# Four gated mixer layers on one core: routing and layernorms placed inside the stages beside them

## The chip, the cores and the metric

The kernel runs on one core of a Trainium2 chip. The metric is the device time of one execution in microseconds (us), as the median of several runs. TensorE (PE) multiplies matrices, VectorE (DVE) and ScalarE (ACT) do the element-wise work, GpSimd (POOL) does some of it and issues the indirect transfers, and SyncE (SP) issues the plain ones.

## What is computed

4096 tokens (16 batches of 256) of 128 features pass four layers, each of the form

```python
xn = layernorm(x)
s = attention_i(xn)
g = silu(ffn_i(xn))
x = x + s * g
```

- Layer 0: causal linear attention with 16 heads of 8 (softplus of q and k, cumulative sums) and a gated feed-forward of 384 hidden features with integer weights.
- Layer 1: q and k are normalised per head and rotated, then causal softmax attention, 16 heads. The feed-forward picks for each token one of 8 experts by the largest affinity to a centroid; `out = xn + alpha * (relu(layernorm(xn) * ln_g[e] + ln_b[e]) @ w1[e] + b1[e]) @ w2[e] + b2[e])`, with the relu around the first product and its bias, and alpha the sigmoid of that affinity.
- Layer 2: latent attention (8 heads that share two latent key and value heads of 32), and 32 experts of 64 hidden features, of which each token's six largest in softmax plus bias are weighted and summed, with a shared expert of 128.
- Layer 3: attention over channels, and 16 experts that each pick the 512 tokens with the highest score.

All is fp32.

## The kernel before

A tile is 128 tokens; there are 32 (`TILES`), held as `x`, `xn`, `s`, `g` and `v` in SBUF, and `xnT`, the transpose of `xn`. A block is four tiles (`BLOCKS` = 8), the unit of a 512-column product. The program is a sequence of stages (`gated_mixers_kernel`, L3257). Each stage opens its own buffers and semaphores (`scope`, L61), writes one instruction list per engine, and ends in a barrier of all engines. Inside a stage the order on each engine is written out by hand: `unrolled_pipeline(steps, n)` (L52) issues in slot t each step for item t minus its lag, and attention stages loop over slots with fixed offsets (`TURN_TOPS_AT`, `SCORE_LAG`, ...). Engines meet only through semaphores.

The stages, in order, with their prefixes: the constants and the load of x (`constants_stage`), layernorm 0 (`n0`), projection and softplus (`p0`), linear attention (`a0`); feed-forward 0 (`f0`: weights unpacked, then `ffn_stage`, L202), layernorm 1 with the residual (`n1`), rotary projection (`p1`, L349), softmax attention (`a1`, L1246), routing of layer 1's experts (`f1r`, L2029), the sorted experts (`f1e`, L2224), layernorm 2 (`n2`); latent attention (`a2`: fold, operands, softmax, L611), routing of layer 2's experts (`f2r`, L2404), the summed experts (`f2e`, L2516); channel attention (`a3`), chosen experts (`f3`) and the last residual.

What the change touches:

- Softmax attention (`a1`) works on groups of four heads, 64 groups and 77 slots. In a slot TensorE computes scores for one group and the row maxima's inputs (`a_top`) for a later one, in two halves; ScalarE takes the Exp, GpSimd masks it (`keep`), VectorE reduces the tops (`reduce_tops`) in two halves, and once per four slots (n = 6, 10, 14, ..., 66) `negate_tops` makes `a_ntop`, which TensorE transposes (`turn_tops`). The latent attention (`a2a`) is the same scheme with 32 groups and 39 slots; its `turn_tops` is in every second slot.
- Routing of layer 1 (`f1r`): VectorE computes token statistics and the normalised tokens (into `v`), TensorE the affinities, VectorE picks the expert and, in a chain of about 20 small operations that each wait for the one before (`link`), the place (`slot`) of each token in a list sorted by expert. GpSimd scatters the 32 tiles to `f_sorted_x` in DRAM. Beside that the experts' w1 is scaled by `ln_g` and its bias corrected by `ln_b`, both written to DRAM (`rows1`), and `g` is filled with xn plus alpha times b2.
- Sorted experts (`f1e`): 24 blocks of 256 sorted tokens. GpSimd gathers per block two sets of weight rows (w1 with bias, w2) into a ring of three buffers; TensorE's order in slot s is `project(s - 1)`, `turn(s)`, `down(s - 2)`; ScalarE copies the transposed tokens (`copy_x(s)`), then applies the Relu (`hidden(s - 1)`); VectorE takes the result, SP stores it; afterwards GpSimd gathers the results back token by token.
- Routing of layer 2 (`f2r`): SP loads router and all expert weights, TensorE computes logits, VectorE a chain over 1024 elements per partition, TensorE transposes the weights `keep`, ScalarE copies them and SP stores them to DRAM as `f2_rows`.
- Summed experts (`f2e`): 17 units (a shared expert and 16 pairs) per block, 136 in all; a unit is a gate and an up product, Silu on ScalarE, the product of the two and the token weight on VectorE, and a down product two slots later. `per_block` steps follow the last unit of a block with lags of 4 (take), 5 (Silu of the output), 6 (residual), 7 (statistics), 8 (root), 9 (normalise), 10 (transpose), 11 (copy) and 13 (next layer's logits).

Of the kernel before, what the change touches and what calls it, by code (L numbers as in the profile page):

```python
# [6 lines left out]
F32 = mybir.dt.float32  # L7
# [7 lines left out]
P = 128  # L15
# [70 lines left out]
def constants_stage(nc, on, dram):  # L86

    ctx, sb, pb, sem = scope(nc)
    with ctx:
        filled, shaped, loaded = sem("c_filled"), sem("c_shaped"), sem("c_loaded")  # L90
        block = ctx.enter_context(nc.Block())

        @block.sync
        def _(sp):
            sp.dma_start(on.x[:, :, :], dram["x"].rearrange("(t p) d -> p t d", p=P)).then_inc(loaded, 16)
            sp.wait_ge(loaded, 16)

        @block.gpsimd
        def _(pool):
# [18 lines left out]
            pool.wait_ge(shaped, 1)  # L118

# [82 lines left out]
def ffn_stage(nc, on, name, chunks, w_sb):  # L202

    ctx, sb, pb, sem = scope(nc)
    with ctx:
        h = [[sb(f"{name}_h{k}_{c}", [P, COLS]) for c in range(chunks)] for k in range(2)]
        silu = [sb(f"{name}_silu{k}", [P, COLS]) for k in range(2)]
        gate_ps = [pb(f"{name}_gate{k}", [P, COLS]) for k in range(2)]
        up_ps = [pb(f"{name}_up{k}", [P, COLS]) for k in range(2)]
        down_ps = [pb(f"{name}_down{k}", [P, TPB, P]) for k in range(2)]  # L210
        s_proj, s_gate_free, s_up_free, s_down, s_down_free = (
            sem(f"{name}_{w}") for w in ("proj", "gatefree", "upfree", "down", "downfree"))
        block = ctx.enter_context(nc.Block())

        def unit(i, k, c):

            return i * chunks + c, (k * chunks + c) % 2

        @block.tensor
        def _(pe):  # L220
            pe.sem_inc(s_down, 2)

            def project(i, k):
                cols = on.xnT[:, bass.ts(i, COLS)]
                for c in range(chunks):
                    n, b = unit(i, k, c)
                    pe.wait_ge(s_gate_free, n + 1)
                    nc.tensor.matmul(gate_ps[b][:, :], w_sb["gate"][:, c, :], cols, start=True, stop=True)
                    pe.wait_ge(s_up_free, n + 1)
                    nc.tensor.matmul(up_ps[b][:, :], w_sb["up"][:, c, :], cols, start=True, stop=True)\  # L230
                        .then_inc(s_proj, 1)
# [1799 lines left out]

# [1343 lines left out]
```

## Time and profile before

| | |
|---|---|
| median of 3 runs | 2318.25 us (2318.18 to 2320.49) |
| profiled execution, its own time | 2321.45 us |
| its span (first to last instruction) | 2319.9 us |
| mean granted TensorE clock | 0.875 |
| PE busy | 1801.5 us (78%) |
| DVE busy | 1191.1 us (51%) |
| ACT busy | 818.7 us (35%) |
| POOL busy | 501.3 us (22%) |

Busy times are of one profiled execution; a line of the profile names the kernel's line, the engine, the operation and output <- input. PEclk is the TensorE clock that was granted in a stretch, 1.00 for 2.4 GHz and 0.50 for 1.2 GHz. An engine's share of the whole span says little here, since the stages have different limits.

### The profile page before, as it was taken

The page shows a single profiled execution, that of the slowest core. Times are in us where ns is not written, and L with a number is a line of the kernel's source. Part 1 is how long each engine was busy: PE and PEld are TensorE (multiplying, and loading weights), DVE is VectorE, ACT ScalarE, POOL GpSimd, SP SyncE. Part 2 cuts the span into 40 slices and gives each one's busy share as a digit, 9 for nine tenths or more (in the row PEclk, how much of TensorE's full clock was granted, in tenths as well). Part 3 has the DMA queues.
Part 4 walks back from the last instruction along what each step waited for, and adds up shares of the span by engine and source line. Part 5 has one row for each costly group of instructions (what it writes and reads, how often), then busy time and mean ns, then how long its engine had stood idle before and what let it go on. Part 6 is the DMA issues. An engine that isn't in the chain of part 4 may idle for free. (4 is left out here: it accounts for less than half of the span.)

```text
span 2319.9 us, 46571 instructions
## 1 busy us (share of the span) xinstructions
PE 1801.5 (78%) x18942; PEld 1282.1 (55%) x18942; DVE 1191.1 (51%) x2617; ACT 818.7 (35%) x1432; POOL 501.3 (22%) x547
## 2 busy tenths in 40 slices
PE   5489864799997687078997699999837887579884
PEld 2367442677775577056775366666526666345552
DVE  5455368577764200524552555555567664463333
ACT  1544224255552033123442222332325565142221
POOL 0122026133330633500000000000001111016883
PEclk9699887599995599588998799999969999689997
DMA  1000000000002355100002232222210000224554
GB/s 43 3 3 3 11 0 4 3 3 2 3 2 93 103 152 147 36 20 2 3 3 60 59 95 92 91 96 92 68 38 2 1 2 2 49 66 109 104 119 103
DMA packets 100086, 109.51 MB, mean 47 GB/s; under 512 B 19880, under 2 KB 67504, under 8 KB 99760
## 3 DMA queue, kind: packets, MB, share of 16 engines
q1 hardware_dynamic: 82736, 80.93, 11.3%
q0 software_dynamic: 17152, 25.75, 5.2%
q8 instruction: 146, 2.39, 0.4%
q14 instruction: 52, 0.43, 0.1%
HBM read 84.87 MB, written 21.77 MB: 46 GB/s over the span
## 5 line engine op out<-in xcount | busy, mean ns | idle before, releaser
L2655 DVE TENSOR_TENSOR f2e_prod<-f2e_upp,f2e_silu 128x512 f32<-128x512 f32 x136 | 94.0, 691 | 172.1 <-PE f2e_upp L2590 159.2
L2600 PEld LDWEIGHTS f2e_downp<-f_down,f2e_h 128*128 128x128 f32 x1088 | 142.6, 191 | 64.8 <-issue 61.9
L2628 ACT ACTIVATE f2e_silu<-f2e_gatep 128x512 f32<-128x512 f32 x136 | 81.2, 597 | 255.1 <-PE f2e_gatep L2586 255.1
L1586 DVE TENSOR_REDUCE a_tops<-a_top 128x6 f32<-128x768 f32 x128 | 122.3, 955 | 71.6 <-PE a_top L1399 71.6
L2586 PE MATMUL f2e_gatep<-xnT_sb,f_gate 128*128 128x512 f32 x272 | 141.7, 603 | 3.1 <-PEq L69 3.1
L2600 PE MATMUL f2e_downp<-f_down,f2e_h 128*128 128x128 f32 x1088 | 143.3, 275 | 0.5 <-DVE f2e_h L2666 0.5
L1475 ACT ACTIVATE a_probs<-a_score 128x768 f32<-128x768 f32 x128 | 103.8, 811 | 112.1 <-PE a_score L1389 112.1
L1714 POOL MEMSET a_one_of<- 128x128 f32 x1 | 0.2, 204 | 649.1 <-POOLq L69 649.1
L2590 PE MATMUL f2e_upp<-xnT_sb,f_up 128*128 128x512 f32 x272 | 139.9, 596 | 0.0
L1533 POOL TENSOR_SCALAR_AFFINE_SELECT a_probs<-a_probs 128x512 f32<-128x512 f32 x128 | 81.2, 635 | 220.0 <-ACT a_probs L1475 220.0
L1363 PE MATMUL a_score<-a_qkT,a_kM 32*128 32x256 f32 x512 | 95.0, 448 | 17.6 <-ACT a_probs L1475 17.5
L885 DVE TENSOR_REDUCE a2a_tops<-a2a_top 128x6 f32<-128x768 f32 x64 | 61.4, 959 | 89.9 <-PE a2a_top L760 65.0
L3071 POOL DMA_INDIRECT f_sums<-f3e_scaled,f3e_given x64 | 100.6, 1572 | 31.0 <-issue 17.4
L197 PE MATMUL n_turned<-ident,xn_sb 128*128 128x128 f32 x96 | 20.2, 361 | 105.0 <-DVE xn_sb L187 105.0
L1375 PE MATMUL a_top<-a_kM,a_qkT 32*128 32x256 f32 x512 | 98.1, 461 | 2.0 <-DVE a_kM L1608 2.0
L3127 ACT ACTIVATE f3e_silu<-f3e_gatep,f3e_w_bias 128x512 f32<-128x512 f32 x64 | 44.0, 687 | 144.1 <-PE f3e_upp L3097 144.1
L3060 POOL DMA_INDIRECT f3e_xg<-f_table,f3e_taken x64 | 61.9, 967 | 126.5 <-DVE f3e_taken L3141 105.9
L2590 PEld LDWEIGHTS f2e_upp<-xnT_sb,f_up 128*128 128x128 f32 x272 | 52.3, 192 | 66.1 <-issue 65.9
L2666 DVE TENSOR_TENSOR f2e_h<-f2e_prod,f2e_weight 128x512 f32<-128x512 f32 x128 | 87.2, 682 | 0.0
L3153 DVE SCALAR_TENSOR_TENSOR f3e_h<-f3e_upp,f3e_w_bias,f3e_silu 128x512 f32<-128x512 f32 x64 | 48.1, 751 | 62.4 <-ACT f3e_silu L3127 62.4
L836 ACT ACTIVATE a2a_probs<-a2a_score 128x768 f32<-128x768 f32 x64 | 51.9, 811 | 79.9 <-PE a2a_score L750 79.9
L1723 POOL TENSOR_TENSOR a_sqk<-a_tk,a_wk 128x1024 f32<-128x1024 f32 x16 | 37.7, 2357 | 194.6 <-ACT a_tk L1987 194.6
(513 smaller groups left out, 4646.1 us busy)
## 6 DMA issues: line engine op xcount, KB each, us to landing
f2e_weight<-f_rows SPq DMA_DIRECT2D x256, 128.0 KB, 2.9
f3e_w_gate<-in_f_gate SPq DMA_DIRECT2D x16, 256.0 KB
f3e_w_up<-in_f_up SPq DMA_DIRECT2D x16, 256.0 KB
f3e_w_down<-in_f_down SPq DMA_DIRECT2D x16, 256.0 KB
f1e_x<-f_sorted_x SPq DMA_DIRECT2D x24, 128.0 KB, 2.4
f_sorted_y<-f1e_y SPq DMA_DIRECT2D x24, 128.0 KB, 1.8
f_w<-in_f_w SPq DMA_DIRECT2D x1, 2048.0 KB, 7.9
f_sorted_x<-xn_sb SPq DMA_DIRECT2D x1, 2048.0 KB
```

The source lines that it names most:

```text
L1363: nc.tensor.matmul(blocks(i)[:, 0:3:2, :], k[r, 0:P], q[r, :], start=True, stop=True)
L1375: nc.tensor.matmul(top_ps[:, c, 0:SEQ], qt[r, P:SEQ], kt[r, :], start=True, stop=True)
L1475: nc.scalar.activation(out, score_ps[:, :, 0:CW].rearrange("p c (a q) -> p c a q", q=P), ACT.Exp, scale=softmax_scale).then_inc(S["exp"], 1)
L1533: nc.gpsimd.affine_select(out=diagonal, in_=diagonal, compare_op=ALU.is_ge, fill=0.0, base=0, pattern=[[0, 4], [1, P]], channel_multiplier ...
L1586: nc.vector.tensor_reduce(tops[:, :, lo:lo + 2].rearrange("p a c -> p c a"), banks.rearrange("p c (a k) -> p c a k", k=P), AX.X, ALU.max)\
L2586: nc.tensor.matmul(gate_ps[n % 2][:, :], w_sb["gate"][:, q, :], cols, start=True, stop=True)\
L2590: nc.tensor.matmul(up_ps[n % 2][:, :], w_sb["up"][:, q, :], cols, start=True, stop=True)\
L2600: ins = nc.tensor.matmul(down_ps[i % 2][:, t, :], h[n % 3][:, t * P:(t + 1) * P], w_sb["down"][:, q, :], start=(q == 0 and t == 0), stop=( ...
L2628: nc.scalar.activation(silu[n % 3][:, :], gate_ps[n % 2][:, :], ACT.Silu).then_inc(S["silu"], 1)
L2655: nc.vector.tensor_tensor(prod[n % 2][:, :], up_ps[n % 2][:, :], silu[n % 3][:, :], ALU.mult)\
L2666: nc.vector.tensor_tensor(h[n % 3][:, :], prod[n % 2][:, :], weight[m % 4][:, :], ALU.mult)\
L3071: nc.gpsimd.indirect_dma_start(out=sums, out_offset=bass.IndirectOffsetOnAxis(ap=given[k][:, c:c + 1], axis=0), in_=scaled[k][:, c, :], in ...
```

## The change

1. Constants, layernorm 0 and projection become one `front_stage`: x arrives in eight loads, and statistics, normalise, transpose, projection, takes and Abs/Exp follow block by block in a written order; then eight times Ln and the last sum (`finish`).
2. `ffn_stage` is dropped. Feed-forward 0 runs through the summed experts' stage, now `summed_units_stage`, with 3 units per block and no token weights (VectorE's product goes directly to `h`), and so takes in the residual, layernorm 1 and, with the same lags, the affinities to layer 1's centroids. `n1` is dropped.
3. The routing stage of layer 1 is dropped. Picking the expert goes into the rotary projection on VectorE (`choose`, batches 1 to 5; two count products on TensorE behind batch 9, the copy of the counts at 12), whose ring of PSUM buffers shrinks from 4 to 3. Token statistics, normalise, the slot arithmetic, the 32 scatters (slots 30 to 61) and the transfers that build the weight rows in DRAM go into the softmax attention. w1 is no longer scaled: the gathered rows carry ln_g and ln_b, and `copy_x` applies them; the rows of w2 carry b2 (640 columns in place of 512), and the take adds it. alpha and `xn + alpha * y` are applied at the end.
4. In the sorted experts the gather of block j waits for the take of block j - 3 in place of its down product.
5. The routing stage of layer 2 is dropped. The router's columns become part of the latent operands' products, the chain goes into the latent attention's slots 1 to 24, Exp into slot 4, transposes and copies into slots 35 and 36, the stores onto SP. Eight of 17 units' weights are loaded into `v` during the latent attention, nine at the start of the experts.

The new main program and the core of the diff:

```diff
-        constants_stage(nc, on, dram)
-        layernorm_stage(nc, on, "n0", on.x, on.xn, on.xnT, False)
-        project_stage(nc, on, "p0", of("a0"), 16)
+        front_stage(nc, on, "p0", dram["x"], of("a0"))
         linear_attention_stage(nc, on, "a0", of("a0"), 16)
-        integer_ffn(nc, on, "f0", of("f0"), 384)
-        layernorm_stage(nc, on, "n1", on.x, on.xn, on.xnT, True)
...
+            choice = centroid_experts(nc, chosen, "f1", of("f1"), 8)
+            integer_ffn(nc, on, "f0", of("f0"), 384, choice)
...
+                rope_project_stage(nc, on, "p1", of("a1"), 16, rstd, shift, choice)
+                softmax_attention_stage(nc, on, "a1", of("a1"), 16, 8 ** -0.5, rstd, shift, choice)
```

`front_stage`, the order on VectorE and on ScalarE, and one step of each:

```diff
+            def take(i):
+                if i == 0:
+                    dve.wait_ge(S["w"], 32)
+                for n in (2 * i, 2 * i + 1):
+                    dve.wait_ge(S["prod"], n + 1)
+                    for j, z in enumerate((on.q, on.k, on.v)):
+                        ins = nc.vector.tensor_tensor(z[:, 2 * n:2 * n + 2, :], prod_ps[n % 2][:, :, j, :],
+                                                      bias[:, j:j + 1, :].broadcast_to([P, 2, D]), ALU.add)
+                    ins.then_inc(S["taken"], 1)
...
+            for i in range(4):
+                statistics(i)
+            shift(0)
+            statistics(4)
+            invert(0)
+            normalise(0)
+            normalise(1)
+            normalise(2)
+            statistics(5)
+            statistics(6)
+            statistics(7)
+            shift(1)
+            normalise(3)
+            take(0)
+            invert(1)
+            for i in range(1, BLOCKS):
+                if i + 3 < BLOCKS:
+                    normalise(i + 3)
+                take(i)
+            for i in range(BLOCKS):
+                finish(i)
...
+            root(0)
+            copy_xT(0)
+            copy_xT(1)
+            copy_xT(2)
+            root(1)
+            for i in range(BLOCKS):
+                if i + 3 < BLOCKS:
+                    copy_xT(i + 3)
+                exps(i)
+            for i in range(BLOCKS):
+                logs(i)
```

Rotary projection, VectorE (`choose` by batch, shortened) and the place in the order:

```diff
+                if b == 1:
+                    nc.vector.tensor_reduce(best[:, :], aff[:, :, :], AX.X, ALU.max).then_inc(C["chain"], 1)
+                elif b == 2:
+                    nc.vector.tensor_tensor(pick[:, :, :], aff[:, :, :], wide_best, ALU.is_equal).then_inc(C["chain"], 1)
...
-            unrolled_pipeline([(scale, 0), (variances, 0), (inverse, 0), (total, 1)], BATCH)
+            unrolled_pipeline([(scale, 0), (variances, 0), (inverse, 0), (choose, 0), (total, 1)], BATCH)
```

Softmax attention, VectorE, ScalarE and GpSimd:

```diff
+                if 1 <= n <= TILES // 2:
+                    for t in (2 * n - 2, 2 * n - 1):
+                        ins = nc.vector.bn_stats(ln_stats[:, t, :], on.xn[:, t, :])
...
+                elif NORM_AT <= n < NORM_AT + TILES // 2:
+                    dve.wait_ge(R["rstd"], 1)
+                    for t in (2 * (n - NORM_AT), 2 * (n - NORM_AT) + 1):
+                        ins = nc.vector.tensor_scalar(token_rows[:, t, :], on.xn[:, t, :], mean_var[:, t, 0:1],
+                                                      ln_rstd[:, t:t + 1], ALU.subtract, ALU.mult)
...
                 if is_group(n, TOP_LAG + 1):
                     reduce_tops(*group_at(n, TOP_LAG + 1), 1)
+                layernorm_step(n)
+                slot_step(n)
                 if batch_at(n, TURN_TOPS_AT) is not None:
                     negate_tops(batch_at(n, TURN_TOPS_AT))
...
+                t = n - SCATTER_AT
+                if 0 <= t < TILES:
...
+                    nc.gpsimd.indirect_dma_start(
+                        out=choice["sorted_x"],
...
+                        in_=token_rows[:, t, :], in_offset=None).then_inc(R["placed"], 16)
```

Sorted experts (GpSimd, ScalarE, VectorE):

```diff
                 if j >= WB:
-                    pool.wait_ge(S["down"], j - WB + 1)
+                    pool.wait_ge(S["y"], j - WB + 1)
...
-                nc.scalar.activation(xT[k][:, :], turn_ps[:, :], ACT.Copy).then_inc(S["xT"], 1)
+                act.wait_ge(w_in[j % WB], (j // WB + 1) * 32)
+                nc.scalar.activation(xT[k][:, :], turn_ps[:, :], ACT.Identity, scale=w1[j % WB][:, LN_COLS:LN_COLS + 1],
+                                     bias=w1[j % WB][:, LN_COLS + 1:LN_COLS + 2]).then_inc(S["xT"], 1)
...
-                nc.vector.tensor_copy(y[k][:, :, :], down_ps[k][:, :, :]).then_inc(S["y"], 1)
+                b2 = w2[j % WB][:, chunks * D:chunks * D + D].unsqueeze(1).broadcast_to([P, RT, D])
+                nc.vector.tensor_tensor(y[k][:, :, :], down_ps[k][:, :, :], b2, ALU.add).then_inc(S["y"], 1)
```

Latent attention (VectorE's order, SyncE) and the summed units:

```diff
                 if is_group(n, 1):
                     reduce_tops(*group_at(n, 1), 1)
+                route_step(n)
...
+            sp.wait_ge(S["exp"], 2 * NG * KEYS_DONE)
+            for dst, src in route["early"]:
+                sp.dma_start(dst, src).then_inc(R["early"], 16)
...
+            if rows is not None:
+                load(1, 1)
+                load(2, 0)
+                for q in late:
+                    load_late(q)
...
+                if rows is None:
+                    if n >= 3:
+                        dve.wait_ge(S["down"], n - 2)
+                    nc.vector.tensor_tensor(h[n % 3][:, :], up_ps[n % 2][:, :], silu[n % 3][:, :], ALU.mult)\
+                        .then_inc(S["h"], 1)
+                    return
```

## Rows read from the trace of the kernel before

**Rows 1.** Busy time by stretch: us, busy time (instructions) by engine, PEclk, DMA share, GB/s.

```profile
0.00:90.44 90.44, 31.45 (x96) 16.56 (x96) 43.49 (x148) 30.20 (x18) 2.41 (x15) 0.82 0.10 28
253.39:350.00 96.61, 72.61 (x320) 45.39 (x320) 47.04 (x138) 30.01 (x46) 12.89 (x8) 0.86 0.00 1
...
407.86:729.65 321.79, 291.85 (x4696) 219.08 (x4696) 202.76 (x356) 151.17 (x243) 89.35 (x153) 0.88 0.01 3
729.65:803.79 74.14, 52.59 (x228) 45.74 (x228) 35.90 (x144) 7.72 (x12) 31.38 (x32) 0.50 0.40 129
...
1252.50:1305.17 52.67, 20.23 (x96) 17.11 (x96) 25.94 (x55) 5.72 (x9) 0.00 (x0) 0.53 0.28 74
```

**Rows 2.** Groups by form in 0 to 90.44: busy us, mean ns, idle before.

```profile
L345 ACT ACTIVATE p_terms<-p_terms 128x4096 f32<-128x4096 f32 x4 | 14.2, 3609 | 0.0
...
L187 DVE TENSOR_SCALAR xn_sb<-x_sb,n_mv,n_rstd 128x128 f32<-128x128 f32 x32 | 8.3, 344 | 0.0
...
L324 DVE TENSOR_TENSOR g_sb<-p_prod,p_bias 128x256 f32 x16 | 6.8, 425 | 13.4 <-PE p_prod L312 13.4
...
L176 DVE BATCH_NORM_STATS2 n_stats<-x_sb 128x6 f32<-128x128 f32 x32 | 6.3, 282 | 11.7 <-PEq L69 11.7
```

**Rows 3.** Timeline in layer 2's experts: start, duration, instruction.

```profile
1406.77 1.02 PE L2586 MATMUL f2e_gatep<-xnT_sb,f_gate 128*128 128x512 f32 x2
...
1409.38 1.02 PE L2586 MATMUL f2e_gatep<-xnT_sb,f_gate 128*128 128x512 f32 x2
...
1417.80 1.28 ACT L2628 ACT_TABLE_LOAD   x1
...
1419.09 0.60 ACT L2628 ACTIVATE f2e_silu<-f2e_gatep 128x512 f32<-128x512 f32 x1
```

**Rows 4.** Timeline of the last block's chain in that stage.

```profile
1673.33 0.69 DVE L2673 COPY g_sb<-f2e_downp 128x512 f32<-128x512 f32 x1 [1.54 <-PE f2e_downp L2600]
...
1683.04 0.60 ACT L2644 ACTIVATE f_score<-f2e_logitp 128x512 f32<-128x512 f32 x1 [0.67 <-PE f2e_logitp L2616]
```

**Rows 5.** Timeline of VectorE in the rotary projection.

```profile
366.64 0.96 DVE L489 TENSOR_TENSOR s_sb<-p_scaled,p_turned 128x256 f32<-128x256 f32 x1
367.71 0.69 DVE L475 TENSOR_TENSOR p_scaled<-p_raw,p_direct 128x512 f32<-128x512 f32 x1
...
375.52 0.69 DVE L475 TENSOR_TENSOR p_scaled<-p_raw,p_direct 128x512 f32<-128x512 f32 x1
...
376.85 0.95 DVE L498 TENSOR_SCALAR p_var<-p_var 128x512 f32<-128x512 f32 x1
...
378.05 0.41 DVE L489 TENSOR_TENSOR s_sb<-p_scaled,p_turned 128x256 f32<-128x256 f32 x1
378.57 0.69 DVE L475 TENSOR_TENSOR p_scaled<-p_raw,p_direct 128x512 f32<-128x512 f32 x1
```

**Rows 6.** Softmax attention: Exp activations in two stretches; then the timeline.

```profile
456.00:696.00 240.00, 92.96 (x115) 1.00 0.01 2
699.90:712.40 12.50, 3.24 (x4) 0.50 0.01 1
...
521.71 0.23 DVE L1603 COPY a_ntop<-a_halves 128x256 bf16<-128x256 bf16 x1
...
522.17 0.33 PE L1341 MATMUL a_pv<-ident_bf,a_ntop 128*128 128x128 bf16 x3
```

**Rows 7.** Timeline of the sorted experts.

```profile
848.95 0.94 POOL L2264 DMA_INDIRECT f1e_w<-f_rows,f_w_row  x1 [3.38 <-PE f1e_downp L2318]
...
854.13 1.99 PE L2308 MATMUL f1e_hiddenp<-f1e_xT,f1e_w 128*128 128x256 f32 x8 [1.72 <-DMA f1e_w<-in_f_w,f_w_row]
```

**Rows 8.** Groups by form in 1252.5 to 1305.17.

```profile
L2476 DVE TENSOR_TENSOR f2r_prob<-f2r_prob,f2r_col 128x1024 f32<-128x1024 f32 x2 | 2.4, 1224 | 0.1
```

**Rows 9.** Timeline of the latent attention.

```profile
1129.30 0.23 DVE L902 COPY a2a_ntop<-a2a_halves 128x256 bf16<-128x256 bf16 x1
...
1131.33 0.28 PE L688 MATMUL a2a_top<-ident_bf,a2a_ntop 128*128 128x128 bf16 x2
```

More of the change, by code:

```diff
@@ L2524, in summed_experts_stage, with summed_units_stage @@
+def summed_units_stage(nc, on, name, w_sb, rows=None, route=None, late=None):
+    UNITS = len(w_sb["gate"])
     N = BLOCKS * UNITS
@@ L2575, in load, with load_late @@
                         .then_inc(weighed[m % 4], 16)
-            unrolled_pipeline([(load, 0)], N)
+            def load_late(q):
+                for dst, src in late[q]:
+                    sp.dma_start(dst, src).then_inc(arrived[q], 16)
+            if rows is not None:
+                load(1, 1)
+                load(2, 0)
+                for q in late:
+                    load_late(q)
+                unrolled_pipeline([(lambda n, k: load(n, k) if n > 2 else None, 0)], N)
         @block.tensor
@@ L2618, in logits @@
                 ins.then_inc(L["logit"], 1)
-            unrolled_pipeline([(project, 0), (down, 2), (per_block(turn), 10), (per_block(logits), 13)], N)
+            after = [(per_block(logits), 13)] if route is not None else []
+            unrolled_pipeline([(project, 0), (down, 2), (per_block(turn), 10)] + after, N)
         @block.scalar
@@ L2702, in normalise, with early_weights, early_loads, top_experts @@
                 ins.then_inc(L["norm"], 1)
-            unrolled_pipeline([(product, 0), (weigh, 1), (per_block(take), 4), (per_block(add), 6),
+            weights = [(weigh, 1)] if rows is not None else []
+            unrolled_pipeline([(product, 0)] + weights + [(per_block(take), 4), (per_block(add), 6),
                                (per_block(statistics), 7), (per_block(normalise), 9)], N)
             dve.wait_ge(L["norm"], BLOCKS)
-def top_experts(nc, on, name, dram, experts, top_k, route):
+EARLY_UNITS = 8
+def early_weights(on):
+    return {w: on.v[:, j * EARLY_UNITS:(j + 1) * EARLY_UNITS, :] for j, w in enumerate(("gate", "up", "down"))}
+def early_loads(on, dram):
+    loads = []
+    for w, first in early_weights(on).items():
+        loads += [(first[:, 0:1, :], dram[f"shared_{w}"].unsqueeze(1)),
+                  (first[:, 1:, :], dram[f"pair_{w}"][0:EARLY_UNITS - 1, :, :].rearrange("e p f -> p e f"))]
+    return loads
+def top_experts(nc, on, name, dram, experts, rows, route):
     ctx, sb, pb, sem = scope(nc)
```

907 lines of the change are left out of this document (451 added, 456 removed).

## The prediction, before the changed kernel was run

> **What bounds the kernel now.** I read the profile as a row of stages. Every stage ends in a barrier of all engines, so what a stage costs is the distance from its start to the next stage's start, and idle time can only be won inside a stage or by dropping one. The busy time by stretch comes first [rows 1]. The reader is to see three kinds of stretch. In the softmax attention (407.86 to 729.65) TensorE is busy 291.9 of 321.8 us: it is the bound. In the routing of layer 1's feed-forward (729.65 to 803.79) and of layer 2's (1252.50 to 1305.17) no engine is bound: the granted clock is 0.50 and 0.53, VectorE is busy 35.9 of 74.1 and 25.9 of 52.7 us, in chains of small dependent operations. In the front (0 to 90.44), and in feed-forward 0 with its layernorm (253.39 to 350.00), load, layernorm, projection, softplus and so on follow one another. Then come the groups and instructions inside the stretches [rows 2 to 9]. The change leaves the work of TensorE nearly as it is and moves the chains beside it.
>
> **The routing stages go.** All 74.1 us of the first and 52.7 us of the second leave the path [rows 1]: -126.8. What they did comes back elsewhere, and is priced below.
>
> **Front, -32.** Constants, layernorm 0 and projection become one stage in eight blocks. Its work on VectorE, by the rows of before [rows 2]. Per block of four tiles, statistics 6.3/8 and about a third of that for the aggregates, 1.1, normalise 8.3/8 = 1.04, takes six of 0.42 that overlap to 0.33, and a hand-over, 2.1. The four first blocks' statistics cannot end before about 8.5 us (the whole x landed at 11.7, the idle time before the statistics [rows 2]; now w and bias stand behind the fourth block on SP's queue, so the last block lands near 14). In the order written out, VectorE then does statistics 4 (11.4), normalises 0 to 2 (14.8), statistics 5 to 7 (18.7), normalise 3 and take 0 (22), four rounds of normalise + take at 3.25 (35) and three takes at 2.9 (two groups with the 0.3 to 0.4 of waiting for TensorE that each has before): 44. ScalarE keeps up (one copy of 0.6 and four terms of about 0.57 per round) and has the last Exp at 46.4, a table load of 1.28, then 16 Ln at 0.57 = 9.1; the last `finish` and the barrier end at 58.5. Before, the 14.2 us of Exp and Ln, and Abs ahead of them, stood alone after the takes [rows 2]. 90.4 - 58.5 = 32; between 26 and 37, as arrival and ScalarE's small operations may each be a few us off.
>
> **Feed-forward 0, +4.** It takes the scheme of layer 2's experts, with 24 units in place of 136, and layernorm 1 moves in. One unit is 2.61 us at full clock [rows 3]; 24 are 62.6, less 1.8 for the first two without a down product, plus 3.4 because the first two run at half clock, as they did before. If nothing stalled, this with 4 groups of transposes (0.45 each) and 3 logits (0.9) inside the loop would be 68.7. But a block has only three units, and every third slot ScalarE has in its order: Silu, Silu of the output, table load 1.28, root, copy of xT, table load 1.28 [rows 3], so the next Silu ends 6.4 us after the slot's start instead of 4.2. VectorE then does product (0.69), two operations for the residual (1.45) and reciprocal and normalise (1.3): 9.9 us. TensorE reaches this block's transposes at 7.8 and waits 2.2 us. Four blocks are transposed in the loop: +8.8. Behind slot 22 the rest is a chain; one block's alone, from the take to the last activation, is 1673.33 to 1683.64 = 10.3 us [rows 4], and here the steps of blocks 5, 6 and 7 are queued one behind another on VectorE: 27 us. The sum: 22 slots 57.4 - 1.8 + 3.4, transposes with their waits 4 x 2.65 = 10.6, logits 2.7, the rest from slot 22 on 27.4, barrier 0.8: 100.5 against 96.6 [rows 1]. Ends: -10 if the chain is hidden, +9 if each block waits 3 us and the tail 32.
> The Trainium skill ("ScalarE: Activation LUTs", What ACT_TABLE_LOAD costs) speaks against this part: a change of set costs the load and a drain, about 2.66 us in all. By that rule each block would wait 2.8 us longer, an estimate of +14 to +22. The row has the next Silu 1.29 us after the load's start [rows 3]: no drain shows, so the trace disagrees and 1.28 stands.
>
> **Rotary projection, +1.5.** VectorE sets the pace, 2.60 us per batch (three in 7.81, from 367.71 on). At the one batch where before it does an extra operation of 0.95 us, the pace is 3.05 [rows 5]: half of an insertion is lost in waits that are there anyway. Six insertions of 0.43 to 0.7 would be 2.9 in full; I take 1.1, and 0.4 for a fourth load that the first product waits for. The three instead of four PSUM buffers are free as VectorE is the bound. Ends 0.5 and 4.
>
> **Softmax attention, +6.** VectorE gets, between its two reductions of a slot, token statistics (0.45, slots 1 to 16), slot arithmetic (0.2 to 0.6, slots 1 to 17), aggregates (17 to 20) and normalise (0.53, slots 24 to 39): about 30 us in 77 slots. A reduction has some 1.5 us of slack before TensorE wants its bank again, so most of this is hidden by TensorE's own 4.17 us per slot (115 activations, two a slot, in 240 us [rows 6]). What is not hidden stands behind `negate_tops`: ntop is ready at 521.94 and TensorE transposes it at 522.17 [rows 6], a slack of 0.2; behind that wait stand the next slot's scores and everything after them. In eight of the slots with that step (6, 10, 14, 18, 26 to 38) the additions of 0.5 to 0.9 reach TensorE: 8 x 0.65 = 5. The 32 scatters, now one a slot on GpSimd, have 4.17 us a slot for 1.3 of issue and 1.3 of `keep`: hidden. The fills and the copies of the weights in DRAM have 320 us for some 10 MB: hidden. Ends 1 and 15. Add a little for the first slots.
>
> **Sorted experts, +12.5.** Here the pace is a loop of buffers, not an engine: the down product of block j-3 ends (848.7), GpSimd issues two gathers (from 848.95 on), and the hidden product of block j starts at 854.13 [rows 7], 5.4 us later; the loop closes with 3.73 of TensorE, 9.2 for two blocks (4.6 each). The change lengthens exactly this loop: the gather now waits for the take's result instead of the product (+0.45); the copy of xT, now with gain and shift out of the gathered rows, waits for the gather and stands before the hidden product (+0.5), and queued behind it on ScalarE are the activations of block j-1, which TensorE needs only 1.9 us later; the rows of w2 are 2560 B instead of 2048 (+0.15). 10.3 for two blocks: 23 x 0.55 = 12.5. Ends +7 (alternate blocks keep some slack) and +18.
>
> **Layer 2's latent attention and experts, +6.** The chain of the route has 1.22 us per operation over 1024 elements [rows 8]; one goes into most slots. The tops are ready at 1129.5 and TensorE uses them at 1131.33 [rows 9]: 1.8 us of slack holds it, except the scan, which I take at twice the price of the others (+0.7). At the end 8 transposes and 8 copies of 0.6 stand in slots that are already a chain over ScalarE: two times about 2.4, +5. One more load in the fold stage +0.3, the larger v rows nothing. In the experts nine units' weights are loaded late, ahead of the rows of units 3 and later on the same queue: +0.5, at most 6.
>
> **Sum.** -126.8 - 32 + 4 + 1.5 + 6 + 12.5 + 6 = -128.8. The profiled execution took 2321.45 us (span 2319.9 and 1.55 around it), so this profile would be 2192.6; the median of before, 2318.25, is 3.2 lower, and the forecast follows it: 2189.5.
>
> **The rivals.**
> (a) The fused feed-forward 0 does run at TensorE's pace and the front ends with arrival: the trace of layer 2's experts is for it (their blocks hide the same steps, but over 17 units); the same chain over 3 units is against it. -12 and -5: 2173. Chance 0.12.
> (b) VectorE becomes the bound in both softmax stages. It is busy 202.8 of 321.8 us now and would be at 235, which is against; but port sharing is for it: in the rotary stage the same addition takes 0.96 beside GpSimd's work and 0.41 without [rows 5]. The Trainium skill ("SBUF — State Buffer", Who interferes with whom) calls the shared pair an exclusive lock. If every slot from 1 to 39 loses 0.6 us, and half the slots of the latent stage: +20, 2210. Chance 0.14.
> (c) The sorted experts lose the clock. TensorE works 3.73 of 5.15 us there instead of 3.73 of 4.6; the route stage and the sparse ends of stages run at 0.5 granted. At half clock a block is 7.4: for half of the blocks +28, for all +55: 2217 to 2245. Chance 0.06.
> (d) Slower than before: VectorE's added waits in the softmax attention take the clock away there. At half clock an activation comes every 3.13 us and not every 2.09 [rows 6], 2.1 us a slot. It decides from 62 slots on (129/2.09): all slots that score, and if the sorted blocks then follow at half clock too, 2189 + 125 + 55 = 2369. TensorE is at 1.00 for 240 us without a gap now, which is against it. Chance 0.02.
>
> **How the numbers follow.** Forecast 0.66, (a) 0.12, (b) 0.14, (c) 0.06, (d) 0.02. The forecast's own range, its ends added as independent: 2174 to 2205. The range for 8 in 10 takes in (a) and (b) and the nearer end of (c): 2168 to 2218. No change within 0.2% (about what a measurement of this kernel can tell) would need all but (d) to be wrong: 0.01. Faster 0.97, slower 0.02.
>
> **What would show it.** Right: the first linear-attention transpose near 58.5 us; the transposes of feed-forward 0 waiting for xn about 2 us per block; the sorted blocks alternating or even at 5.1 to 5.2 us; softmax slots still 4.17 on average outside the eight; no stage between the attention and the sorted experts. Wrong: a granted clock of 0.5 within these stages, scatters that stretch the `keep` chain, or a sorted pace of 4.6.

## The result

The changed kernel takes 2203.63 us (median of 4 runs, 2191.64 to 2210.58); before it is 2318.22 us (4 runs, 2315.72 to 2320.49). The ratio is 0.950, 95% interval 0.9452 to 0.9549. The profiled execution took 2191.64 us, with a span of 2189.9 us: 130.0 us less than the span before. The forecast for a profile was 2192.6, for the median 2189.5. The total of the profile was met to 1 us, the median missed by 14 us; and two terms of the sum were wrong by more than 12 us each, in opposite directions.

Busy time by stretch of the changed kernel, with the columns of [rows 1]:

```profile
0.00:56.61 56.61, 27.14 (x96) 16.13 (x96) 44.71 (x164) 34.66 (x61) 2.41 (x15) 0.90 0.15 44
219.37:315.59 96.22, 84.23 (x384) 57.82 (x384) 51.56 (x160) 42.67 (x63) 0.00 (x0) 0.87 0.00 1
315.59:375.43 59.84, 27.55 (x68) 14.71 (x68) 49.91 (x88) 24.41 (x50) 35.18 (x38) 0.73 0.02 4
375.43:691.06 315.63, 281.36 (x4696) 213.15 (x4696) 223.79 (x477) 153.80 (x246) 127.85 (x185) 0.93 0.12 35
691.06:894.09 203.03, 107.92 (x624) 95.92 (x624) 36.63 (x104) 56.35 (x131) 77.73 (x80) 0.78 0.39 112
907.83:953.13 45.30, 35.48 (x144) 21.65 (x144) 10.09 (x26) 9.45 (x18) 0.00 (x0) 0.81 0.09 26
953.13:1174.26 221.13, 200.51 (x3724) 152.57 (x3724) 124.95 (x280) 86.82 (x125) 0.54 (x2) 0.93 0.05 12
1174.26:1553.50 379.24, 368.04 (x1728) 236.75 (x1728) 208.08 (x408) 113.51 (x178) 0.00 (x0) 0.99 0.30 94
```

They are, in order: front, feed-forward 0 with layernorm 1, rotary projection, softmax attention, sorted experts, latent fold and operands, latent attention, summed experts of layer 2. The same stretches of the trace of before give the differences (us):

| term | forecast | in the profile |
|---|---|---|
| two routing stages | -126.8 | -126.8 |
| front (90.4 to 56.6) | -32 | -33.8 |
| feed-forward 0 with layernorm 1 (96.6 to 96.2) | +4 | -0.4 |
| rotary projection (57.9 to 59.8) | +1.5 | +2.0 |
| softmax attention (321.8 to 315.6) | +6 | -6.2 |
| sorted experts (175.3 to 203.0) | +12.5 | +27.7 |
| latent attention (+2.8, +3.8), experts of layer 2 (-0.5) | +6 | +6.1 |
| everything else | 0 | +1.4 |
| sum | -128.8 | -130.0 |
| from the profile to the median | -3.2 | +12.0 |

So the total fits partly by luck: the softmax attention came out 12 us too low and the sorted experts 15 us too high. Three things want a cause: 15 us too much in the sorted experts, 12 us too little in the softmax attention, and a profile that lies 12 us below the median.

What to see in the sorted experts: the timeline, answering to [rows 7] (start, duration, instruction, idle time before it and what ended it), over a pair of blocks at full clock:

```profile
784.03 0.42 DVE L2477 TENSOR_TENSOR f1e_y<-f1e_downp,f1e_w 128x256 f32<-128x256 f32 x1 [9.55 <-PE f1e_downp L2435]
...
784.72 0.94 POOL L2383 DMA_INDIRECT f1e_w<-f_rows,f_w_row  x1 [7.78 <-DVE f1e_y L2477]
...
785.97 0.95 POOL L2383 DMA_INDIRECT f1e_w<-f_rows,f_w_row  x1 [0.30 <-issue]
...
790.28 0.56 ACT L2449 ACTIVATE f1e_xT<-f1e_turnp,f1e_w 128x256 f32<-128x256 f32 x1 [6.70 <-DMA f1e_w<-f_rows,f_w_row]
...
790.95 1.96 PE L2425 MATMUL f1e_hiddenp<-f1e_xT,f1e_w 128*128 128x256 f32 x8 [3.22 <-DMA f1e_w<-f_rows,f_w_row]
...
792.97 1.95 PE L2435 MATMUL f1e_downp<-f1e_w,f1e_h 128*128 128x128 f32 x16
...
794.95 0.42 DVE L2477 TENSOR_TENSOR f1e_y<-f1e_downp,f1e_w 128x256 f32<-128x256 f32 x1 [6.76 <-PE f1e_downp L2435]
```

This is the loop of the buffers link by link: take 784.03, gathers from 784.72, the copy of xT at 790.28 when both sets of rows are there, hidden product 790.95, down product 792.97, next take 794.95: 10.92 us for two blocks. Before, the same loop without take and copy ran at 9.1 to 9.6 us a pair, the clock at 1.00 throughout. The stage of before, and its loop from first to last take (the last column but two is the granted clock):

```profile
803.79:979.09 175.30, 98.08 (x624) 87.56 (x624) 36.64 (x104) 50.79 (x129) 77.81 (x80) 0.81 0.42 121
821.00:925.42 104.42, 86.99 (x586) 78.89 (x584) 9.78 (x24) 41.68 (x110) 39.67 (x42) 1.00 0.55 158
```

But that is not all of it. The changed loop at four pairs, from take to take:

```profile
743.83:756.43 12.60, 9.34 (x53) 8.47 (x52) 0.84 (x2) 4.68 (x12) 3.78 (x4) 0.86 0.49 136
756.43:770.32 13.89, 10.44 (x53) 9.20 (x52) 0.85 (x3) 4.04 (x10) 3.78 (x4) 0.75 0.43 124
784.03:794.95 10.92, 7.70 (x53) 7.04 (x52) 0.85 (x2) 3.11 (x8) 3.78 (x4) 1.00 0.53 157
794.95:805.84 10.89, 7.71 (x53) 7.03 (x52) 0.85 (x3) 4.09 (x11) 3.78 (x4) 1.00 0.56 159
```

TensorE waits for the gather once in every pair, 2.7 to 3.5 us (34.7 us in 11 waits). In five of the 11 pairs the granted clock also falls: to 0.86 on average in three of them, which take 12.4 to 12.6 us, and to 0.75 in two, which take 13.7 and 13.9. PE is then busy 9.34 or 10.44 us for the work that took 7.70. The 11 pairs take 129.8 us; eleven of 10.9 would be 119.9. So the excess over before of 27.1 us from first to last take (131.5 against 104.4) is 17.2 of loop and 9.9 of clock.

### The profile page after: what moved, and what is told of

Read it like the earlier page. It is cut to its first block and busy times, and to the rows that moved or that the text cites. A ratio compares the mean times of both kernels' runs of the same rounds, so it can differ in the third digit from the quotient of the medians.

```text
span 2189.9 us, 45885 instructions
## 1 busy us (share of the span) xinstructions
PE 1745.0 (80%) x18718; PEld 1241.9 (57%) x18718; DVE 1182.9 (54%) x2644; ACT 835.5 (38%) x1485; POOL 494.7 (23%) x539
## 5 line engine op out<-in xcount | busy, mean ns | idle before, releaser
L2634 PEld LDWEIGHTS f2e_downp<-f_down,f2e_h 128*128 128x128 f32 x576 | 75.4, 191 | 34.2 <-issue 33.3
L2425 PE MATMUL f1e_hiddenp<-f1e_xT,f1e_w 128*128 128x256 f32 x192 | 55.8, 442 | 39.9 <-DMA f1e_w<-f_rows,f_w_row 34.7
L2477 DVE TENSOR_TENSOR f1e_y<-f1e_downp,f1e_w 128x256 f32<-128x256 f32 x24 | 10.2, 425 | 141.2 <-PE f1e_downp L2435 141.2
L2634 PEld LDWEIGHTS f2e_downp<-v_sb,f2e_h 128*128 128x128 f32 x512 | 67.1, 191 | 32.9 <-issue 28.2
L3170 PE MATMUL f3e_downp<-f3e_w_down,f3e_h 128*128 128x128 f32 x512 | 61.4, 278 | 19.4 <-DVE f3e_h L3218 19.4
L2634 PE MATMUL f2e_downp<-f_down,f2e_h 128*128 128x128 f32 x576 | 75.8, 275 | 0.5 <-DVE f2e_h L2713 0.5
```

The source lines that it names most:

```text
L2634: ins = nc.tensor.matmul(down_ps[i % 2][:, t, :], h[n % 3][:, t * P:(t + 1) * P], w_sb["down"][q], start=(q == 0 and t == 0), stop=(q == U ...
```

## The experiments

**Which stages spread.** The changed kernel unedited, twice.

> The changed kernel once more, to see which stages spread. The sum of the forecast hit, but two stages missed in opposite directions: the softmax attention took 6 us less than before (forecast +6) and the sorted experts 28 us more (forecast +12.5). Theory A (the spread is TensorE's clock in the sorted experts): there a pair of blocks takes 10.9 us while the granted clock is 1.00 and 12.6 or 13.9 when a half-clock stretch of 3.4 or 6.8 us falls in it; this profile shows again 10.9 as the shortest pair and a different number of long ones, every other stage but the softmax attentions within 1.5 us of the first profile. Theory B (clock in the softmax attention): the sorted experts are equal to 2 us and the softmax attention differs by 5 to 15 us. Time 2191 to 2211 either way.

> The changed kernel, a third profile: softmax attention either near 315.6 or near 323 to 325 us, the sorted experts 203 to 208, with 10.9 us as the shortest pair of blocks, and times of 2191 to 2200 with the short form, 2200 to 2215 with the long.

Measured: 2207.15 us (4 runs, 2198.45 to 2214.69; ratio 0.9511, 0.9484 to 0.9539), then 2194.9 us for the one run of the second. Sorted experts 206.2 us in both profiles, 10.9 us again the shortest pair at the start, but six and seven pairs of 12.4 to 13.9 in place of five. The softmax attention took 315.7 and 314.1 us. Theory A holds for the sorted experts in these three profiles; that all other stages stay within 1.5 us does not (layer 2's experts took 382.0 us in the second profile, 379.2 in the first). What B speaks of showed itself in the next runs.

**The loop of buffers.** One more buffer, for the gathered weight rows and for the tokens, which have the same constant:

```diff
-    WB = 3
+    WB = 4
```

> Four buffers instead of three for the weights and tokens of the sorted experts. Theory (the pace is the loop take, two gathers, copy of xT, products, take: 10.9 us for WB - 1 blocks): with WB - 1 = 3 blocks in the loop it would allow 3.64 us per block, less than TensorE's own 3.73, so the blocks come every 3.75 to 3.9 us and the stage takes 203 - 23 x 1.9 = 160 us or a little less, as the half-clock windows go too: time about 2150 to 2160. Rival (the gathers' own rate bounds: 0.59 MB of weight rows and 0.26 MB of tokens and results per block): a block takes 4.4 us or more, the stage 172 us or more, 2165 or more.

Measured: 2153.98 us (4 runs, 2146.84 to 2154.59; ratio 0.9263, 0.9237 to 0.9288). This beats both kernels. Its softmax attention and its sorted experts:

```profile
374.53:699.41 324.88, 292.07 (x4696) 218.21 (x4696) 224.38 (x477) 153.91 (x246) 127.94 (x185) 0.89 0.12 34
699.41:853.06 153.65, 92.39 (x624) 84.94 (x624) 36.63 (x105) 56.62 (x131) 78.29 (x80) 0.80 0.52 148
```

The blocks come every 3.73 to 3.79 us up to the last two, which follow faster, and the stage is 49 us shorter. The theory of the loop holds, and no half-clock pair is left: take to take 83.8 us for the 24 blocks, where the changed kernel has 131.5. The rival (rate of the gathers) falls: the same gathers now keep up with 3.74 us a block. TensorE waited for a load of tokens only once in the changed kernel's stage (3.5 us), so it is the weight rows' buffer that counts. The first row is a surprise: up to the end of the softmax attention this is the changed kernel's own program, and yet that stage took 324.9 us and not 315.6.

The same on the kernel before:

> The kernel before with four buffers in its sorted experts. Theory (there too the pace is the buffers' loop, 9.3 us a pair): blocks every 3.74 us, 22 x (4.66 - 3.74) = 20 us less, 2298, so that the change with four buffers is worth 2298 - 2153 = 145 us where with three it is worth 115. Rival (gathers or the store bound the pace before): less than 10 us gained.

Measured: 2295.98 us (4 runs, 2294.77 to 2297.07; ratio 0.9884, 0.9861 to 0.9907), blocks every 3.74 us, 83.7 us from take to take where 104.4 were. That is 22 us under the 2318.22 of the first series, where 20 were expected, and 28.6 under the median of before taken beside it (2324.53); from first to last take it is 20.7. With four buffers on both sides the change is worth 142 us, with three 115. The difference of 27 us is what the longer loop and its clock ate, as the takes say too (131.5 - 104.4).

**The links of the loop, one by one.** First the take without b2, with the gather's wait as before:

```diff
-                    pool.wait_ge(S["y"], j - WB + 1)
+                    pool.wait_ge(S["down"], j - WB + 1)
...
-                b2 = w2[j % WB][:, chunks * D:chunks * D + D].unsqueeze(1).broadcast_to([P, RT, D])
-                nc.vector.tensor_tensor(y[k][:, :, :], down_ps[k][:, :, :], b2, ALU.add).then_inc(S["y"], 1)
+                nc.vector.tensor_copy(y[k][:, :, :].rearrange("p t d -> p (t d)"), down_ps[k][:, :, :].rearrange("p t d -> p (t d)")).then_inc(S["y"], 1)
```

> The take leaves b2 out and so reads no weight row, and the gather waits for the down product again as in the kernel before (the output lacks b2). Theory: the take's 0.43 and its hand-over leave the loop, a pair of blocks at full clock 10.9 - 0.5 = 10.4 us, stage -6 us, and less again if fewer half-clock windows occur. Rival (the whole excess of 1.7 us a pair comes with the gather's wait): 9.2 to 9.5 us a pair.

Then the copy without gain and shift, then both:

```diff
-                act.wait_ge(w_in[j % WB], (j // WB + 1) * 32)
-                nc.scalar.activation(xT[k][:, :], turn_ps[:, :], ACT.Identity, scale=w1[j % WB][:, LN_COLS:LN_COLS + 1],
-                                     bias=w1[j % WB][:, LN_COLS + 1:LN_COLS + 2]).then_inc(S["xT"], 1)
+                nc.scalar.activation(xT[k][:, :], turn_ps[:, :], ACT.Copy).then_inc(S["xT"], 1)
```

> In the sorted experts the copy of xT applies no gain and shift and so does not wait for the gather; the gather still waits for the take (the output lacks ln_g and ln_b). Theory: the copy's 0.57 and its hand-over leave the loop take, gathers, copy, products: a pair of blocks at full clock 10.9 - 0.65 = 10.25 us. Rival (the copy is hidden beside something else and the take is all): 10.9 us as in the changed kernel.

> Both: the take leaves b2 out and the gather waits for the down product again, and the copy of xT waits for no gather (the output lacks b2, ln_g and ln_b). What is left against the kernel before are the rows of w2 of 2560 B in place of 2048, read from a buffer in DRAM. Theory: a pair 10.9 - 0.5 - 0.65 = 9.7 to 9.8 us, 0.4 to 0.5 over the 9.2 to 9.5 of before, which is then the price of the longer rows. Rival (row length costs nothing, the two waits are all): 9.2 to 9.5.

Measured: 2188.34 us (2 runs), 2180.53 (1 run) and 2178.10 (1 run). Pairs at full clock: 10.3 to 10.7 us (take free), 10.0 to 10.3 in most (copy free), 9.5 to 9.8 in most (both); 10.9 with neither, 9.1 to 9.6 before. The timeline of the last of these, first takes of two pairs that follow each other:

```profile
747.17 0.42 DVE L2474 COPY f1e_y<-f1e_downp 128x256 f32<-128x256 f32 x1 [5.65 <-PE f1e_downp L2435]
747.41 0.94 POOL L2383 DMA_INDIRECT f1e_w<-f_rows,f_w_row  x1 [3.88 <-PE f1e_downp L2435]
...
756.65 0.42 DVE L2474 COPY f1e_y<-f1e_downp 128x256 f32<-128x256 f32 x1 [5.32 <-PE f1e_downp L2435]
```

9.48 us from first take to first take; GpSimd is released by the down product (747.41) and not by the take. The take's link is 0.5 us, the copy's 0.65 to 0.75; some 0.2 to 0.3 over the pairs of before remain with both gone, most likely the rows of w2 of 2560 B (I expected 0.4 to 0.5 for them; that the rest is row length was not separated from the change of source). The first and the third of these kernels still had three pairs each of 11.4 to 13.9 us at a lower clock, the second none; so their times from first to last take, 121.2, 113.8 and 116.1 us, don't order as their loops do: a pair's clock (1.7 to 3 us) is worth more than a link.

**The order of the products.** With three buffers, and then with four:

```diff
-            unrolled_pipeline([(project, 1), (turn, 0), (down, 2)], n_blocks)
+            unrolled_pipeline([(down, 2), (project, 1), (turn, 0)], n_blocks)
...
-            unrolled_pipeline([(copy_x, 0), (hidden, 1)], n_blocks)
+            unrolled_pipeline([(hidden, 1), (copy_x, 0)], n_blocks)
```

> Three buffers as in the changed kernel, but the down product of block j-1 and its activations stand ahead of the hidden product and the copy of xT of block j, on TensorE and on ScalarE. Theory (the down product of block j-1 waits for the gather of block j only because it stands behind it in TensorE's order): the loop then spans three blocks instead of two: 0.4 take + 5.9 gathers + 0.6 copy + 1.5 hidden product + 0.6 last activation + 2.0 down = 11 us, 3.7 to 4.3 us per block in place of 5.45, the stage 165 to 178 us, time 2155 to 2175. Rival (order is nothing, each block waits for its own gather): blocks still 5.3 us or more, stage above 195 us.

> Four buffers and the new order of down products and activations together. With four buffers alone the blocks already come every 3.74 us, TensorE's own time. Theory: nothing more is to be had from the order, stage within 2 us of the four-buffer kernel, 2147 to 2155. Rival: the reorder exposes the activations of a block (its last one 0.5 us ahead of the down product no longer has a hidden product before it), a block takes 0.3 to 0.5 us more, +7 to +12 us.

Measured: 2175.05 us (4 runs; ratio 0.936, 0.9333 to 0.9388) with three buffers and 2171.15 us (5 runs, 2167.8 to 2175.91; ratio 0.9346, 0.9324 to 0.9367) with four. Blocks every 4.71 us in both, whatever the buffers. The first result seemed to miss the theory's 3.7 to 4.3 only by a little; the second shows that it is another bound. Four buffers with the new order, the timeline:

```profile
763.11 2.05 PE L2435 MATMUL f1e_downp<-f1e_w,f1e_h 128*128 128x128 f32 x16 [0.71 <-ACT f1e_h L2459]
765.00 1.89 PE L2425 MATMUL f1e_hiddenp<-f1e_xT,f1e_w 128*128 128x256 f32 x8
...
766.12 1.64 ACT L2459 ACTIVATE f1e_h<-f1e_hiddenp,f1e_w 128x256 f32<-128x256 f32 x4 [2.61 <-PE f1e_hiddenp L2425]
766.73 0.38 PE L2414 MATMUL f1e_turnp<-ident,f1e_x 128*128 128x128 f32 x2
...
767.82 2.05 PE L2435 MATMUL f1e_downp<-f1e_w,f1e_h 128*128 128x128 f32 x16 [0.71 <-ACT f1e_h L2459]
```

The down product now waits 0.71 us in each block for the activations that follow directly on its hidden product; in the old order the next block's hidden product stands between. The rival's mechanism holds, at more than its price: 0.97 us a block where 0.3 to 0.5 were expected, and 17 us in all where 7 to 12 were. The new order takes the gather out of the down product's way and pays for it with a wait of its own. It is worth having only against the three-buffer loop (2175 against 2204), not beside a fourth buffer (2171 against 2154).

**Square roots left out.** In the summed units and in the softmax attention a copy stands for the square root:

```diff
-                nc.scalar.activation(std[:, :], rstd[:, :], ACT.Sqrt).then_inc(L["std"], 1)
+                nc.scalar.activation(std[:, :], rstd[:, :], ACT.Copy).then_inc(L["std"], 1)
...
-                    nc.scalar.activation(ln_std[:, :], ln_rstd[:, :], ACT.Sqrt).then_inc(R["std"], 1)
+                    nc.scalar.activation(ln_std[:, :], ln_rstd[:, :], ACT.Copy).then_inc(R["std"], 1)
```

> The square roots of the layernorms in the two stages of summed units and in the softmax attention are left out (a copy stands in their place), so ScalarE changes no table there. Theory: feed-forward 0 pays its 1.6 us of waiting per block, and 2.6 us in each of the last blocks, for the two table loads around the root: blocks come every 9.2 us in place of 10.8, and the stage takes 83 to 87 us instead of 96; in layer 2's experts only the last block gains, 2 to 3 us. In the softmax attention the one stall of 1.65 us at slot 13 goes, and the clock does not fall there. Rival (VectorE's chain residual, reciprocal, normalise sets the wait): feed-forward 0 stays at 93 or more.

Measured: 2200.95 us (2 runs). Feed-forward 0 took 89.1 us, 7.1 less, where 83 to 87 were expected; its transposes come every 9.3 us (262.93, 272.21, 281.50 in the trace) and not every 10.82. The changed kernel's rows, then this one's:

```profile
270.05 1.28 ACT L2665 ACT_TABLE_LOAD   x1
271.35 0.60 ACT L2665 ACTIVATE f0e_silu<-f0e_gatep 128x512 f32<-128x512 f32 x1
...
275.29 0.66 PE L2644 MATMUL f0e_turnedp<-ident,xn_sb 128*128 128x128 f32 x4 [1.44 <-DVE xn_sb L2747]
```

```profile
262.93 0.66 PE L2644 MATMUL f0e_turnedp<-ident,xn_sb 128*128 128x128 f32 x4
...
272.21 0.66 PE L2644 MATMUL f0e_turnedp<-ident,xn_sb 128*128 128x128 f32 x4
```

The wait of 1.44 us is gone with the two table loads, as the theory has it. The last blocks gained nothing (the last four groups of transposes come 4.55, 4.55 and 3.0 us apart in both kernels, and wait for VectorE's `xn`). Layer 2's experts gained nothing either, where 2 to 3 us were expected: from the last take to the last activation it is 10.3 us in both kernels. In the softmax attention the stall went too, and with it 1.6 us. (It stands in slot 21, where the root is issued behind the Exp of group 13; the "slot 13" of the expectation counts groups.)

**VectorE's additions doubled.** Token statistics and normalisation in the softmax attention once more each, into a buffer of their own:

```diff
+                    for t in (2 * n - 2, 2 * n - 1):
+                        nc.vector.bn_stats(st_extra[:, t % 2, :], on.xn[:, t, :])
...
+                    for t in (2 * (n - NORM_AT), 2 * (n - NORM_AT) + 1):
+                        nc.vector.tensor_scalar(ln_extra[:, t % 2, :], on.xn[:, t, :], mean_var[:, t, 0:1],
+                                                ln_rstd[:, t:t + 1], ALU.subtract, ALU.mult)
```

> In the softmax attention VectorE does the token statistics of slots 1 to 16 and the normalisation of slots 24 to 39 twice (another 0.5 us in each of these slots). Theory (additions reach TensorE only in the slot of four in which the tops are negated, 0.23 us of 0.5 now): another 0.5 us there, so groups of four slots take 17.5 us in place of 17.0 for eight groups, +4 us in all, the other slots 4.03. Rival (VectorE's slack is nearly used up): the other slots lengthen too, +12 us or more.

Measured: 2211.92 us (1 run). The stage took 329.2 us. From one transpose of the tops to the next (four slots), from slot 10 on, it is 18.9 (with about 3.4 us at half clock in it), 17.0, 18.5 (with the stall), 17.8, 17.8, 18.3 and 18.3 us. The changed kernel has 16.6, 17.0, 19.8 (with the stall and a stretch at half clock), 17.2 and three times 17.0. The doubled normalisation, in the last four of these, adds 8.5 us of work (16 x 0.53) and 4.0 us of time. With the half-clock time taken off (as below) the whole stage is about 7 us longer for 14 us of added work, half way between theory (4) and rival (12): the changed kernel stands at the edge of VectorE's slack, and about half of anything more is paid.

**The kernel before, a second profile.**

> The kernel before, a second profile. In seven profiles of the changed kernel and its variants, equal up to the end of the softmax attention in five of them, this stage took 315.6 to 316 us in five and 322.8 to 324.9 in three (one more has work added), by where the granted clock falls: late (for the last 15 us or less) or from about 295 us on, for the last 20 to 30. The first profile of before has the early fall (from 292 on, 321.8 us). Theory (it is a matter of the execution and not of the change): some executions of before have the short form too, 312 to 316 us. Rival (the change's shifted start brings the late fall about): 321.5 to 322.5 us again. All else within 3 us of the first profile.

Measured: 2328.06 us (1 run); softmax attention 320.6 us. The theory's short form did not come; the clock fell 30 us before the stage's end again, as the rival has it, and the time is 1 us under the rival's. The other stages together took 8 us more than in the first profile, where each was expected within 3. With the four-buffer version of before (316.9) it gives the comparison at equal clock below.

## Why the prediction was right, and where it was not

**The total.** 2203.63 us lies in the range of 2168 to 2218. Most of the gain are the two routing stages (-126.8 as forecast) and the front (-33.8 against -32). That the profile fits to 1 us is luck, as the two largest errors cancel.

**Sorted experts: the term was mis-sized, and its rival came beside it.** The prediction named the loop and its two new links rightly. It gave the take 0.45 (the run without it: 0.5), the copy 0.5 (0.65 to 0.75), the rows 0.15 (at most 0.3): 1.1 a pair, and 1.6 were measured. That is 17.2 us in place of 12.6. The other 10 us are the rival of the lost clock, which the prediction held for a case of its own, half of all blocks or all of them. It came as a part of the forecast's case instead: in five of 11 pairs in this profile, 9.9 us, and in more of them in others, up to 17 us (134.5 to 139 us from take to take). A granted clock of 0.5 in this stage was one of the prediction's own signs of being wrong. The four-buffer run shows that both parts go with TensorE's waiting: with it gone, pace and clock are both whole. How much of a wait lowers the clock is not shown; the last section has the counts.

**Softmax attention: the step on VectorE was nearly right, the clock was left out.** Each us at half clock costs this stage about 0.33 us (a slot 6.25 us long in place of 4.17, [rows 6]). Time at half clock is twice (1 - PEclk) of the stretch. The stage in four more profiles, two of before (the second with four buffers in its sorted experts) and then two of the changed program (the third unedited one, and the one with the plain copy, which differs only behind this stage):

```profile
408.60:729.20 320.60, 290.42 (x4696) 218.28 (x4696) 202.80 (x356) 151.24 (x244) 89.54 (x153) 0.89 0.01 3
```

```profile
408.50:725.40 316.90, 286.83 (x4696) 216.33 (x4696) 202.73 (x356) 151.03 (x243) 89.29 (x153) 0.90 0.01 3
```

```profile
375.40:689.50 314.10, 279.81 (x4696) 211.88 (x4696) 223.75 (x477) 153.76 (x246) 127.81 (x185) 0.93 0.12 35
```

```profile
374.90:697.70 322.80, 289.70 (x4696) 217.30 (x4696) 223.96 (x477) 153.82 (x247) 127.86 (x185) 0.90 0.12 34
```

With the half-clock time taken off, before comes to 296.3 (321.8 - 0.33 x 77), 297.3 and 296.0 us; the changed program to 301.0, 299.6, 301.5 and, in the four-buffer run, 301.3. At equal clock the change costs the stage +4.3 us, against a forecast of +6. (PEclk is read to 0.01, worth 1 us in each of these.) The -6.2 of the profile is this less some 11 us of clock: the same program showed 314.1 to 324.9 us, the kernel before 316.9 to 321.8. In four of the nine profiles in which this stage is the changed kernel's own, the clock fell 28 to 30 us before the stage's end; in the other five it fell in the last 3 us or not at all. In the three of before it fell 27 to 30 us ahead. The mean of the nine is 319.3 us, of the three 319.8. That a profile of the changed kernel has the short form and not the long one is luck of the execution. Whether the kernel before has a short form at all was not seen: if it has none, part of the lower clock cost is the change's own. This stays open.
How the +4.3 is made differs from the prediction's account. The tops are ready and transposed at

```profile
525.97 0.23 DVE L1826 COPY a_ntop<-a_halves 128x256 bf16<-128x256 bf16 x1
...
526.25 0.34 PE L1550 MATMUL a_pv<-ident_bf,a_ntop 128*128 128x128 bf16 x3
```

with 0.05 us from the end of the one to the start of the other, where [rows 6] had 0.23. The slack is used up, as forecast, and in five of the eight slots it named (18 and 26 to 38; at 14 nothing shows, and 6 and 10 lie in or behind the half-clock start); but of an addition of 0.5 to 0.6 only some 0.2 reaches TensorE (17.0 us for four slots in place of 16.8). I had charged 0.65. What I had not counted is ScalarE: the token layernorm's square root brings two table loads in slot 21,

```profile
468.26 1.28 ACT L1722 ACT_TABLE_LOAD   x1
469.55 0.23 ACT L1722 ACTIVATE a_ln_std<-a_ln_rstd 128x32 f32<-128x32 f32 x1
469.80 1.28 ACT L1684 ACT_TABLE_LOAD   x1
471.09 0.81 ACT L1684 ACTIVATE a_probs<-a_score 128x768 f32<-128x768 f32 x1
```

and TensorE waits 1.64 us for the Exp behind them. A slower first slot (+1.2 before the first Exp) makes up the rest.

**Feed-forward 0: +4 forecast, -0.4 measured, in its range.** The wait per block was 0.95 us once and 1.44 three times, not 2.2; slot 22 came 68.0 us after the stage's start, not 72.3. The rest from slot 22 on took 28.2 us, as forecast. The scheme of the wait (two table loads and a root between two Silu) was confirmed by leaving them out. What the Trainium skill says of a table change ("ScalarE: Activation LUTs", What ACT_TABLE_LOAD costs), about 2.66 us with a drain, the traces of the changed kernel again don't show: the load at 270.05 is followed by the next Silu at 271.35.

**Front, rotary projection, layer 2.** 56.6 against 58.5 us; the Ln's table load stands at 43.85 where 46.4 was forecast, and the rest took 12.8 us where 12.1 were. +2.0 against +1.5. +6.1 against +6, though not made as I said: fold and operands +2.8 (forecast 0.3 of it), latent attention +3.8 (5.7), experts -0.5 (+0.5, with one wait of 2.0 us at the start, where VectorE had waited 3.0 us for a late row of token weights). That this sum is exact is accident.

**From the profile to the median.** I carried over that the median of before lies 3.2 us under its profile. For the changed kernel the profile was the fastest of four executions and the median 12 us above it. The two stages above spread by 15 us between profiles (203.0 to 207.6 and 314.1 to 324.9) and the runs by 19 us (the first four) or 23 (all eight of the two series); the kernel before spreads by 5 us in its first four runs, and by 9 in the seven beside the first experiments. The three profiles of the unedited changed kernel all had the short softmax attention, and two of them were the shortest of their four runs, the third a single one: that its longer runs are those with the long stage is likely and not shown.

**The rivals.** (a), feed-forward 0 at TensorE's pace, did not come: TensorE waited for each group of transposes. (b), VectorE as bound of the softmax stages: not reached, but the doubled additions show how near it is. (c) came in part, as said. (d) needed the clock gone in 62 slots; behind the first 40 us of the stage it was lower for 28 to 30 us at most and a few us at the stall, so in fewer than ten.

## What to carry to other kernels

A loop that is closed over a ring of buffers (consumer, free, gather, producer) has no slack anywhere: each operation put into it is paid in full, so before putting gain, shift or bias into gathered rows look whether one more buffer fits; here it was worth 50 us, nearly half as much as the whole change, and 22 to 29 us already before it. Moving a chain into a stage whose engine has idle time costs little until a wait that already ended last stands behind it: look at the hand-over of that wait (0.23 us here), and count every engine's part, table loads above all. And a sum made from one profile holds the clock that this one execution was granted; compare stages after taking it off, and don't read a gain of 2% of a stage as the change's.

## What was not expected of the hardware

The same program, in the same stage, was granted full clock for all but 43 us in one execution and for all but 72 in another (PEclk 0.93 and 0.89), with 9.3 us between them.

TensorE's clock fell to 0.5 in or just behind some of its waits for a gather and not others of the same length. With waits of about 3.2 us in every pair it fell in five, six and seven of 11 pairs (three profiles of the changed kernel). With the take free (waits of 2.4 to 3.2 us) it fell in three, with the copy free (1.5 to 3.0 us) in none. With both free it fell in three of 11, once behind a wait of 1.93 us; the kernel before waits 1.3 to 1.94 us in every pair, and its clock stayed at 1.00 in all 22 pairs of two profiles. So the length of the wait alone does not decide it, and what does stays open.
